# Attention with a Fourier feed-forward on eight cores: exponentials of two score tiles and one, in periods of three tiles

## The diff under test

From tile 32 on, three tiles make a period. Two of them lie in one PSUM tensor of 2048 columns and get one exponential; the third has its own of 1024. TensorE issues the third tile's score, the next period's two scores, and then one phase of about 8 slots (values of a flexible number of tiles, a Z, filler), dealt by a new plan. The ring of weight tiles grows from 10 to 12, and the buffers of the filler's row halves (xh) shrink from 6 to 4, loaded 2 ahead instead of 4. The head phase and the amount of computation stay.

```diff
-NP = 5
+NP = 6
+HEAD_TILES = 32
+NPER = (2 * NSTEP - HEAD_TILES) // 3
-SLOTS_A_PHASE = 6.7
-SLOTS_FIRST = 7.4
+SLOTS_FIRST = 4.6
+SLOTS_A_PERIOD = 4.7
+PHASE = 8.0
-Z_SLOTS = 5.0
+Z_SLOTS = 2.0
-CHORE_A_PHASE = 1.2
-NXH = 6
-AHEAD = 4
+CHORE_A_PERIOD = 1.0
+NXH = 4
+AHEAD = 2
+def exps_to(u):
+    if u < HEAD_TILES:
+        return u + 1
+    k, i = divmod(u - HEAD_TILES, 3)
+    return HEAD_TILES + 2 * k + (2 if i == 2 else 1)
...
+            rate = SLOTS_FIRST if c < 512 else SLOTS_A_PERIOD
+            credit = min(credit + rate, PHASE)
+            time = min(time + CHORE_A_PERIOD, 2.5)
...
+            left = PHASE
+            need = max(0, c - 4 - done_v)
+            z_lag = 0 if added(zg) < NST else 2
+            z_due = zg < NG - 1 and 32 * zg + 31 <= c + 1 - z_lag
+            in_use = False
+            if now is None and not z_due:
+                q = pick_from(k)
+                if q is not None and (self.all_of(q[0]) <= left - need or need == 0):
+                    now, at = self._begin(q.pop(0)), 0
+            if now is not None:
+                kind = self.jobs[now]
+                n = self.n_slots(kind) - at
+                items += [("f", now, at + i) for i in range(n)]
...
+            n = c + 2 - done_v
+            if n < 4 and not in_use:
+                n = c + 1 - done_v
+            n = min(n, max(need, int(left)), 31 - done_v % 32 if done_v % 32 < 31 else 32)
+            if n >= 2 or need:
+                for u in range(done_v + 1, done_v + 1 + n):
+                    items.append(("v", u))
...
-    ps = [nc.alloc_psum_tensor(f"pS{i}", [128, 1024], F32).ap() for i in range(3)]
+    ps_two = nc.alloc_psum_tensor("pS01", [128, 2048], F32).ap()
+    ps_one = nc.alloc_psum_tensor("pS2", [128, 1024], F32).ap()
+    ps = [ps_two[:, 0:1024], ps_two[:, 1024:2048], ps_one]
...
-            for s in range(NST, NSTEP):
-                step(s)
+            for k in range(-1, NPER):
+                c = HEAD_TILES + 3 * k
+                if k >= 0:
+                    scores(c + 2)
+                if k + 1 < NPER:
+                    scores(c + 3)
+                    scores(c + 4)
+                phase(k)
...
+            def exps_two(u):
+                wait_weights_free(u // 2)
+                if u % 2:
+                    wait_weights_free(u // 2 + 1)
+                sc.wait_ge(s_sc, u + 2)
+                sc.activation(weights(u, 2), ps_two, AF.Exp,
                               bias=-LN64, scale=0.125).then_inc(s_ex, 1)
...
-            for u in range(30, 2 * NSTEP):
+            for u in range(30, HEAD_TILES):
                 exps(u)
+            for k in range(NPER):
+                exps_two(HEAD_TILES + 3 * k)
+                exps(HEAD_TILES + 3 * k + 2)
```

More of the change, by code:

```diff
@@ L43, in added, with unit_of, issued_in @@
     return FEW_ADDED if g < 16 else NST
+def unit_of(u):
+    return (u - HEAD_TILES) // 3
+def exps_to(u):
[3 more added lines that the diff above has]
+    return HEAD_TILES + 2 * k + (2 if i == 2 else 1)
+def issued_in(u):
+    return unit_of(u) if (u - HEAD_TILES) % 3 == 2 else unit_of(u) - 1
 def d1_kinds(cp):
@@ L58, in __init__ @@
         self.head = []
-        self.slots = []
-        self.done = []
-        self.chores = []
+        self.phases = {}
+        self.done = {}
+        self.chores = {}
+        self.valued = {}
         self.chore_ord = {}
@@ L135, in job_ready @@
                 cp = kind[1] % 2
-                return chore_at.get(("U", cp, kind[2], 5 if cp else 3), s) < s - 2
+                return chore_at.get(("U", cp, kind[2], 5 if cp else 3), s) < s - 1
             if kind[0] == "D2":
-                return chore_at.get(("W", kind[1], 9), s) < s - 3
+                return chore_at.get(("W", kind[1], 9), s) < s - 2
             if kind[0][0] == "O":
                 need = [("Q", 56), ("Q", 57), ("V", 3, 15), ("K", 7, 1), ("F", 15)]
-                return all(ended_at.get(k, s) < s - 10 for k in need)
+                return all(ended_at.get(k, s) < s - 7 for k in need)
             if kind[0] == "Q" and kind[1] in EARLY_Q:
@@ L152, in chore_ready @@
                 n = 8 * c[1] + c[2]
-                if n >= 9 and ended_at.get(("D2", 2, 1, 1), s) > s - 4:
+                if n >= 9 and ended_at.get(("D2", 2, 1, 1), s) > s - 3:
                     return False
-                if n >= 2 and chore_at.get(("U", *divmod(n - 2, 8), 1), s) > s - 4:
+                if n >= 2 and chore_at.get(("U", *divmod(n - 2, 8), 1), s) > s - 3:
                     return False
@@ L163, in chore_ready, with pick_from @@
             return all(ended_at.get(k, s) < s for k in need)
[L165 to L168, removed]
+        def pick_from(k):
+            for q in (first, back):
+                if q and job_ready(q[0], k) and self.all_of(q[0]) <= credit + OVERDRAW:
+                    return q
+            return None
+        group, zg, done_v, o2_from = -1, 0, 27, {}
+        for k in range(-1, NPER):
+            c = HEAD_TILES + 3 * k
+            while group < min(c + 3, 2 * NSTEP - 1) // 32:
+                group += 1
+                g = group
+                p, qs = divmod(g, 8)
                 if g == 48:
@@ L179, in _build @@
                     first.append(("K", p + 1, qs))
[L180 to L217, removed]
@@ L218, in _build @@
-            self.chores.append(mine)
-            self.slots.append(here)
-            self.done.append(ended)
+            if k in o2_from:
+                q = o2_from[k] - 56
+                back += [("OF" if q < ONE_PASS else "O2", 8 * q + i) for i in range(8)]
+            rate = SLOTS_FIRST if c < 512 else SLOTS_A_PERIOD
+            credit = min(credit + rate, PHASE)
+            time = min(time + CHORE_A_PERIOD, 2.5)
+            mine, items, ended = [], [], []
+            while todo and chore_ready(todo[0], k) and time > 0.0:
+                e = todo.pop(0)
+                time -= 0.7 if e[0] == "W" and e[2] < 6 else 0.42
+                chore_at[e] = k
+                self.chore_ord[e] = len(self.chore_ord)
+                mine.append(e)
@@ new lines, in _build @@
+            left = PHASE
[11 more added lines that the diff above has]
+                items += [("f", now, at + i) for i in range(n)]
+                credit -= n * self.cost(kind)
+                left -= n * self.cost(kind)
+                self._end(now)
+                ended.append(now)
+                ended_at[kind] = k
+                now, in_use = None, True
@@ new lines, in _build @@
+            n = c + 2 - done_v
[5 more added lines that the diff above has]
+                    items.append(("v", u))
+                    self.valued[u] = k
+                done_v += n
+                left -= n
+            if z_due and not in_use and done_v >= 32 * zg + 31:
+                j = self._begin(("Z", zg))
+                self._end(j)
+                self.z_at[k] = j
+                items.append(("z", j))
+                credit -= Z_SLOTS
+                left -= 2 + 2 * (NST - added(zg))
+                if zg >= 56:
+                    o2_from[k + 2] = zg
+                zg += 1
+            elif not in_use and left >= 2:
+                q = pick_from(k)
+                if q is not None:
+                    kind = q[0]
+                    cost = self.all_of(kind)
+                    if cost <= left + 0.01 or left >= 3.9:
+                        q.pop(0)
+                        j = self._begin(kind)
+                        n = self.n_slots(kind)
+                        if cost > left + 0.01:
+                            n = (n + 1) // 2
+                        items += [("f", j, i) for i in range(n)]
+                        credit -= n * self.cost(kind)
+                        if n == self.n_slots(kind):
+                            self._end(j)
+                            ended.append(j)
+                            ended_at[kind] = k
+                        else:
+                            now, at = j, n
@@ L221, in _build @@
+            self.chores[k] = mine
+            self.phases[k] = items
+            self.done[k] = ended
+        self.first_left = done_v + 1
         assert not todo
@@ L247, in _build @@
         for g in range(2, NG):
-            assert ended_at[("Q", g)] < NST * g - 2
+            assert ended_at[("Q", g)] < issued_in(32 * g) - 1
         for p in range(1, 8):
-            assert ended_at[("K", p, 7)] < 8 * NST * p - 2
+            assert ended_at[("K", p, 7)] < issued_in(256 * p) - 1
         for v in range(1, 4):
             for i in range(16):
-                assert ended_at[("V", v, i)] < 16 * NST * v + i - 2
+                assert ended_at[("V", v, i)] < self.valued[512 * v + 2 * i]
 def build_nc():
@@ L314, in pbuf, with weights @@
     def pbuf(s):
-        return PB[:, (s % NP) * 2048:(s % NP + 1) * 2048]
+        return weights(2 * s, 2)
+    def weights(u, n):
+        at = (u + 4) % (2 * NP) * 1024
+        return PB[:, at:at + n * 1024]
     def psb(g):
```

(60 more changed lines are left out.)

## What the kernel has to compute

```python
def _L0_attn_ref(hidden_states, Wq, bq, Wk, bk, Wv, bv, Wo, bo):
    # H = 1024, NH = 16, HD = 64
    q = (hidden_states @ Wq.T + bq).reshape(B, S, NH, HD).transpose(0, 2, 1, 3)
    k = ...; v = ...                       # the same with Wk, Wv
    scores = jnp.einsum('bhqd,bhkd->bhqk', q, k) * scale
    attn = jax.nn.softmax(scores, axis=-1)
    out = jnp.einsum('bhqk,bhkd->bhqd', attn, v)
    return out.transpose(0, 2, 1, 3).reshape(B, S, H) @ Wo.T + bo

def _L0_ffn_ref(x, w_freq_real, w_freq_imag, bias):
    w = jax.lax.complex(w_freq_real, w_freq_imag)
    x_freq = jnp.fft.fft(x, axis=-1)
    y_freq = jnp.einsum('bnd,do->bno', x_freq, w)
    return jnp.real(jnp.fft.ifft(y_freq, axis=-1)) + bias

xn = _layernorm(x)                         # x is (8, 4096, 1024) float32
return x + _L0_attn_ref(xn, ...) + _L0_ffn_ref(xn, ...)
```

## The kernel as it stood

| | before |
|---|---|
| time, median of 3 | 2076.06 us (2075.69 to 2077.28) |
| profiled execution, its own time | 2075.86 us |
| span of its slowest core (of 8: 2067.2 to 2074.3) | 2074.3 us |
| PE busy | 1882.3 us (91%) |
| ACT busy | 1962.8 us (95%) |
| DVE busy | 1679.2 us (81%) |
| granted TensorE clock, mean | 0.995 |

### Its profile

One profiled execution on the slowest core, in us unless ns is written; L12 is line 12 of the kernel. 1 busy time (PEld: TensorE's weight loads), 2 busy tenths in 40 slices (PEclk: granted clock), 3 DMA queues, 4 the chain that ended last, 5 costly groups with the idle time before them and its releaser, 6 DMA issues.

```text
span 2074.3 us, 42118 instructions; the slowest of 8 cores (2067.2 to 2074.3 us)
## 1 busy us (share of the span) xinstructions
PE 1882.3 (91%) x12224; PEld 716.0 (35%) x12224; DVE 1679.2 (81%) x1905; ACT 1962.8 (95%) x2137; POOL 34.0 (2%) x67
## 2 busy tenths in 40 slices
PE   4989888889999999999999999999999999999876
PEld 2533333234443333343333333333433333333321
DVE  5968898897678788778777877887878888888787
ACT  4989999999999999999999999999999999999995
POOL 0000001000000000000000000000000000000000
PEclk9999999999999999999999999999999999999998
DMA  8432003300021211001121121210002322333474
GB/s 208 152 77 42 12 1 62 57 4 1 1 45 42 62 60 33 2 1 35 51 72 52 42 62 57 56 52 11 7 1 42 92 82 92 103 102 123 139 236 148
DMA packets 65973, 130.74 MB, mean 63 GB/s; under 512 B 7776, under 2 KB 8800, under 8 KB 65632
## 3 DMA queue, kind: packets, MB, share of 16 engines
q1 hardware_dynamic: 55440, 110.65, 16.9%
q0 software_dynamic: 9744, 17.31, 5.3%
q10 hardware_dynamic: 576, 0.09, 0.0%
HBM read 99.19 MB, written 46.14 MB: 70 GB/s over the span
## 4 chain that ended last, share of the span: by engine, by line
PE 64%; ACT 12%; issue 11%; DVE 10%; DMA 1%; ACTq 0%; DVEq 0%; SPq 0%; POOL 0%; POOLq 0%
PE pS L541 21%; PE pO L556 19%; ACT pbuf L682 12%; PE pF L520 5%; PE pF L488 4%; PE pF L479 4%; PE pF L465 4%; DVE psum_p L837 3%; PE pF L472 3%; DMA slots<-x 1%; DVE qbuf L730 1%; PE pF L500 1%; PE pF L573 1%; PE pS L543 1%; DVE xnt L751 1%
## 5 line engine op out<-in xcount | busy, mean ns | idle before, releaser
L682 ACT ACTIVATE pbuf<-pS 128x1024 f16<-128x1024 f32 x2048 | 1904.5, 1072 | 63.5 <-PE pS L543 54.0
L837 DVE TENSOR_TENSOR psum_p<-psum_p,pbuf 128x2048 f16<-128x2048 f16 x864 | 1056.6, 1223 | 188.4 <-ACT pbuf L682 170.1
L541 PE MATMUL pS<-qbuf,kbuf 64*128 64x512 f16 x1888 | 634.0, 381 | 76.9 <-ACT pbuf L682 38.9
L543 PE MATMUL pS<-qbuf,kbuf 64*128 64x512 f16 x1888 | 641.0, 385 | 0.0
L556 PE MATMUL pO<-pbuf,slots 128*64 128x512 f16 x2048 | 542.2, 386 | 1.7 <-DVE po_copy L825 1.6
L558 PE MATMUL pO<-pbuf,slots 128*64 128x512 f16 x2048 | 542.6, 386 | 0.0
L541 PEld LDWEIGHTS pS<-qbuf,kbuf 64*128 64x128 f16 x1888 | 154.5, 93 | 568.2 <-issue 559.5
L556 PEld LDWEIGHTS pO<-pbuf,slots 128*64 128x64 f16 x2048 | 184.4, 109 | 281.0 <-issue 178.8
L558 PEld LDWEIGHTS pO<-pbuf,slots 128*64 128x64 f16 x2048 | 185.0, 109 | 0.0
L543 PEld LDWEIGHTS pS<-qbuf,kbuf 64*128 64x128 f16 x1888 | 155.4, 93 | 0.0
L520 PE MATMUL pF<-xnt,slots 128*128 128x512 f16 x496 | 126.2, 382 | 22.3 <-DVE xnt L751 16.6
(11 more groups left out here) (80 smaller groups left out, 1089.6 us busy)
## 6 DMA issues: line engine op xcount, KB each, us to landing
part_scr<-xh SPq DMA_DIRECT2D x112, 256.0 KB, 2.2
slots<-x SPq DMA_DIRECT2D x32, 512.0 KB, 4.6
xh<-x SPq DMA_DIRECT2D x64, 256.0 KB, 3.1
xh<-part_scr SPq DMA_DIRECT2D x60, 256.0 KB, 3.1
xnt<-part_scr SPq DMA_DIRECT2D x52, 256.0 KB, 4.1
out<-xnt SPq DMA_DIRECT2D x52, 256.0 KB, 2.6
out<-xh SPq DMA_DIRECT2D x12, 256.0 KB, 2.9
wkb<-wk POOLq DMA_DIRECT2D x8, 256.0 KB, 6.1
```

What stands on the lines that cost most here:

```text
L541: te.matmul(b[:, 0:512], k[0:64, kc * 128:(kc + 1) * 128], q[0:64, :], start=True, stop=True)
L543: te.matmul(b[:, 512:1024], k[64:128, kc * 128:(kc + 1) * 128], q[64:128, :], start=True, stop=True, tile_position=(64, 0)).then_inc(s_sc, 1)
L682: sc.activation(pbuf(s)[:, (u % 2) * 1024:(u % 2 + 1) * 1024], ps[sbuf_of(u)], AF.Exp, bias=-LN64, scale=0.125).then_inc(s_ex, 1)
L837: v.tensor_tensor(psb(g), psb(g), pbuf(s), ALU.add).then_inc(s_add, 1)
```

## Timing with the edit

Change in run time: +6.5%.

The changed kernel takes 2213.31 us (median of 4, 2211.53 to 2346.84) against 2076.67 us beside it: 1.0655 times as long, 95% interval 1.0634 to 1.0676, so 6.5% slower. Its profiled execution took 2213.56 us, with a span of 2211.9 us.

A forecast was written before the change was run, and what follows sets the result against it. ScalarE was taken to bound the kernel where the change acts. Tile 32 near 130 us, 672 periods x 2.64 = 1774 us and 16 us of tail gave 1920 us, range 1870 to 1985.

The forecast's parts named there:

- 1774: Whole stretch of periods from tile 32 on: 672 periods at 2.64 us each, 1774 us in all.
- An exponential of 2048 columns should take 1.64 us: ScalarE's wide exponential: 1.64 us, so a three-tile period of 1.64 + 0.93 = 2.57 us instead of 2.83.
- ScalarE starts 0.27 us after the second [score] does: Handover from TensorE to ScalarE at the long exponential: it starts 0.27 us after the pair's second score starts.
- 0.2 us before it is wanted: Margin in the pair's score loop: ScalarE could start the next long exponential about 0.2 us before it is wanted.
- Behind 8 slots the third tile's score comes about when wanted: TensorE's phase: 8 slots take 1.7 us, so the single score is about in time; stall 0.05 to 0.1 us per period.
- The strongest way to slower: VectorE's bursts hold the filler bank, TensorE waits, the single score comes late: 2.95 us a period, 2128 us; slower 0.10.
- 16 us of tail: End of the kernel, after the 672 periods: 16 us added to the sum.
- ScalarE as the bound of the middle before: Kernel before, 600 to 1800 us: ScalarE busy 1180.4 of 1200 us, starved of scores for only 16.4 us.
- the saving of only the fixed part: ScalarE: the change removes the fixed part of one exponential in three, some 0.2 us per instruction.
- tile 32 early in the kernel: Start of the periods behind the head: tile 32 near 130 us, from ScalarE's instruction counts by 300 us.
- that the loop would be narrow: The score ping-pong closes narrowly: the pair's scores may start only when the long exponential ends.

## Review

### Why the prediction was wrong

**The main cause.** The prediction had 1920 us, the kernel took 2213. The change gives the wide exponential one buffer of two score tiles that comes free only at its end, and puts the third tile's score behind a phase of TensorE's work of about 8 slots (a slot is one filler matmul or one tile's values, 0.22 us). ScalarE and TensorE wait in turn, and what the wide exponential saves is too little to pay for it. In the middle of the kernel (1200 tiles) the time rose from 1134 to 1178 us. With the third tile's score moved into the phase it fell to 1146, with the wide exponential split in two instead to 1153, and with both, under the same plan, to 1119; the kernel then took 2133 us. Beside that stand a loss of 49 us in the first 288 tiles behind the head, of which 30 went away when VectorE's chores and additions were thinned, and 34 us at the end.

**Where the 293 us lie.** In the spans of the profiled executions, the 672 periods (three tiles each) took 2038 us and not 1774, 3.03 us each in the mean and not 2.64; 83 us of that excess lie in the 96 early periods, 122 in the 400 of the middle, 60 in the rest. The tail adds 34 us, the head takes 6 off.

**"An exponential of 2048 columns should take 1.64 us" to its successor: mis-sized, 1.76 measured.** I took the price of a column from a 512-column key copy (0.57 us) and a 1024-column transpose copy (0.90). They differ in more than width: the key copy reads its bias from memory. The trace after has the two widths of one and the same instruction: 1874 and 1026 ns, so 848 ns for 1024 columns, and not 700. The price of the narrow one was off as well: 0.93 us is a mean with waits in it. The run of eleven exponentials at 1002.74 us of the kernel before takes 10.19 us from the first start to the last end, and one takes 1.02, so each adds 0.917; three need 2.75 us. In the new order the ends lie 1.77 and 0.917 us apart where nothing is waited for, together 2.69. Merging two exponentials saves 2 x 0.917 - 1.77 = 0.07 us, where the prediction had 2 x 0.93 - 1.64 = 0.22, and 672 of them 44 us, not 148. The Trainium skill, "ScalarE: Activation LUTs", section "What ACT_TABLE_LOAD costs", states 0.833 ns a column, 186 ns with immediate operands, 93 ns more for each pointer operand and 93 ns of overlap between neighbours. By that page the wide exponential would follow in 1.80 us, and the trace agrees within 0.05 us (an estimate from the page).

**"ScalarE starts 0.27 us after the second [score] does": misread, it is 0.49.** In the timeline of before the exponential at 1002.74 stood behind the score at 1002.24, not the one at 1002.47: it needed one tile only. In the trace after, the scores at 1007.02 and 1010.66 are followed by their exponentials at 1007.51 and 1011.15. With 0.49 the pair's loop (the long exponential, the way to the next pair's first score, its second score, the way back) is 1.87 + 0.14 + 0.22 + 0.49 = 2.72 us, longer than the 2.69 of the exponentials themselves; the "0.2 us before it is wanted" did not exist. With most of TensorE's filler left out the period stayed at 2.72 us. So even an ideal run of the change would have had 672 periods of 2.72 and not of 2.57. Against three narrow exponentials without waits (2.75) that is 0.03 us a period, 20 us in the kernel; the rest of the 2.83 of before was waiting, which needs no wide exponential to be taken away.

**"Behind 8 slots the third tile's score comes about when wanted", stall 0.05 to 0.1 us: mis-sized.** By the same 0.49 only 6 slots fit. More than half of the middle's phases have 8 or 9, and their periods are 3.06 and 3.29 us; the mean stall over the floor is 0.22 us. Averages hid this: the mean of 7.1 slots would cost 0.1, but short phases give nothing back. The middle came to 2.94 us where I had said 2.64.

**"The strongest way to slower": half right.** I named a late single score, and both engines stalling in turn, and had 2128 us for it; I gave it a tenth. In the middle the lateness comes from TensorE's own slots: with VectorE's chores and additions reduced to 16 columns and VectorE busy 31% of the time, the middle ran at the same pace. In the early stretch, where Fourier jobs are dealt, it is in good part VectorE's in-order queue as I had described it. There 19 us went away when VectorE consumed first, then added (the middle lost 22 by that), and 30 us when its chores and additions were thinned. Thinning the chores alone gave 10, putting them last 6. In the changed kernel TensorE waits of 7.3 us (for a copy by VectorE) and 2.35 us (for a filler bank) were each followed by matmuls of 0.63 us instead of 0.38, so such a pause cost more than itself: the granted clock is 0.94 in this stretch, 0.99 before.

**"16 us of tail": wrong, 50.** It is the tail of the kernel before. The new plan leaves 14 output jobs over for the time behind the last exponential, where nothing hides them; the plan of before leaves none. The plan is in the source, so this could be read ahead of any run. They go through one bank, TensorE and VectorE taking turns, at 2.24 us a job, some 31 of the 34 us:

```profile
2173.90 1.01 PE L585 MATMUL pF<-xnt,slots 128*128 128x512 f16 x2 [1.23 <-DVE xnt L836]
2175.08 0.69 DVE L836 TENSOR_TENSOR xnt<-pF,xnt 128x512 f32<-128x512 f32 x1 [1.55 <-PE pF L585]
...
2176.13 1.01 PE L585 MATMUL pF<-xnt,slots 128*128 128x512 f16 x2 [1.23 <-DVE xnt L836]
```

Two matmuls take 1.01 us here at the 1.2 GHz level, 0.60 at 2.4 GHz; TensorE is idle more than half of each round, and the granted clock from 2159 us on is 0.59.

**What was right:** ScalarE as the bound of the middle before (though its waits were more than the 16.4 us read: 1273 exponentials at 0.917 fill 1167 of the 1200 us), the saving of only the fixed part, tile 32 early in the kernel (124 us, I had said 130), and that the loop would be narrow.

**What stays open:** how the early 49 us divide between order and load of VectorE; 30 us go with its chores and additions, and most of the rest sits in the first four periods, where it waits for the first frequency weights. That wait was seen in the trace and not taken away by itself. Splitting the wide exponential also let values and additions start on single tiles, and no run tells that from the earlier release of the score buffer. Nor was the old ring, or the old number of xh buffers, tried under the new plan; behind tile 32 the trace shows DMA waits only for the frequency weights, 9.1 us. Of the end, nothing was tried; its cause is read from the plan and the trace.

### What to carry to other kernels

Before widening an instruction, write down the loop of its buffer: the instruction's whole duration (not the distance to the next), plus the way to its producer and back. If that loop is longer than the engine's own time for the period, the loop sets the pace and not the engine; here it was 2.72 against 2.69 us, and three instructions of 1024 columns with a buffer each beat 2048 and 1024 by 27 us over 1200 tiles. Take the price of an instruction from neighbours of its own kind that wait for nothing, not from another instruction or from a mean over a stretch. Look at the distribution of work between two deadlines and not at its mean, because a short phase gives back nothing that a long one has lost. Count what a new schedule leaves for the end.

### What the runs showed of the hardware

- Exponentials of 1024 columns that wait for nothing end 0.917 us apart (the kernel before, 1141 of 1270 neighbours from 600 to 1800 us); one of 2048 columns ends 1.77 us after its neighbour (after). Two narrow ones take 1.83 us, so one instruction's fixed part, seen from the next, is 0.07 us.
- In such a run the starts lie only 0.904 us apart and the durations grow from 1.02 to 1.19 us (before, 1014.10 to 1027.68 us): there a start-to-start distance understates the price, and a mean duration (1.07 us) overstates it.
- From the start of a score matmul to the start of the exponential that waits for it 0.49 us, the matmul's own 0.38 included; from the end of an exponential to the score that waits for it 0.14 us (both after, 1010.30 to 1011.15 us).
- Two pauses of TensorE in the changed kernel were followed by slower matmuls: after waits of 7.3 and 2.35 us its matmuls of 512 columns took 0.63 to 0.64 us each for some 2 to 4 us, instead of 0.38, with a granted clock of 0.58 (134 to 138 us) and 0.67 (332 to 337 us). The pauses of 0.87 us in the middle had no such effect (granted clock 1.00).
